# A planned attention and FFN kernel: the wait of the queries' turn, and a second set of priorities after the last global score

**Profiler page.** The page is one execution under the profiler, slowest core; times in us unless marked ns, Lnnn a source line. Parts: engine busy times, 40 slices in busy tenths (PEclk is TensorE's granted clock), DMA queues, the critical chain, the costliest instruction groups (busy, mean ns, idle before and its releaser), DMA issues.

```text
span 340.7 us, 10763 instructions
## 1 busy us (share of the span) xinstructions
PE 326.1 (96%) x4515; PEld 166.4 (49%) x4515; DVE 272.6 (80%) x733; ACT 296.1 (87%) x353; POOL 9.8 (3%) x34
## 2 busy tenths in 40 slices
PE   7999998999989999989999999999999999999975
PEld 2544554545535543445444445443445545477554
DVE  2899999999999976798986359626659959399995
ACT  1269989999999999999999999999999999975260
POOL 7300000000000000000000000000000000000000
PEclk9999999999999999999999999999999999999999
DMA  7200000000000000000000000000000100000002
GB/s 193 63 3 2 2 3 3 2 2 2 2 3 3 2 2 0 4 3 2 3 2 0 2 2 2 2 4 2 2 0 2 35 1 2 2 5 0 2 25 72
DMA packets 6677, 3.90 MB, mean 11 GB/s; under 512 B 1062, under 2 KB 6502, under 8 KB 6630
## 3 DMA queue, kind: packets, MB, share of 16 engines
q1 hardware_dynamic: 5766, 2.73, 2.9%
q10 hardware_dynamic: 864, 0.49, 0.5%
HBM read 2.17 MB, written 1.05 MB: 9 GB/s over the span
## 4 chain that ended last, share of the span: by engine, by line
PE 53%; DVE 27%; ACT 12%; issue 6%; POOL 0%; ACTq 0%; DVEq 0%; POOLq 0%
PE o_acc L1257 25%; ACT probs L1167 11%; PE scores L1217 8%; PE scores L1393 6%; PE scores L1412 2%; DVE o_sb L1617 2%; PE scores L1283 2%; PE scores L1323 2%; DVE QT_global L1680 1%; PE scores L1367 1%; DVE qs L1459 1%; DVE q_tmp L1467 1%; PE scores L1401 1%; PE scores L1353 1%; DVE att_local L1629 1%
## 5 line engine op out<-in xcount | busy, mean ns | idle before, releaser
L1167 ACT ACTIVATE probs<-scores 128x1024 f32<-128x1024 f32 (+1 forms) x297 | 270.7, 1049 | 7.3 <-PE scores L1222 4.6
L1257 PE MATMUL o_acc<-probs,Vg 128*32 128x256 f32 (+1 forms) x2304 | 144.0, 373 | 2.8 <-ACT probs L1167 1.5
L1257 PEld LDWEIGHTS o_acc<-probs,Vg 128*32 128x32 f32 x2304 | 60.6, 109 | 59.9 <-issue 23.3
L1217 PE MATMUL scores<-QT_global,KT_g 32*128 32x512 f16 (+3 forms) x640 | 53.7, 351 | 1.1 <-ACT probs L1167 0.3
L1217 PEld LDWEIGHTS scores<-QT_global,KT_g 32*128 32x128 f16 x640 | 14.2, 91 | 50.2 <-ACT probs L1167 38.6
L1283 PE MATMUL scores<-ident 128*128 128x512 f16 x133 | 33.5, 401 | 3.3 <-POOL ident L1061 1.9
L1752 DVE SCALAR_TENSOR_TENSOR h<-t_gate,scores 128x352 f32<-128x352 f32 x16 | 8.2, 513 | 27.3 <-ACT t_gate L1177 27.3
L1393 PE MATMUL scores<-wguT,xqT 128*128 128x352 f32 x64 | 26.7, 507 | 0.2
L1283 PEld LDWEIGHTS scores<-ident 128*128 128x128 f16 x133 | 12.9, 102 | 18.9 <-issue 3.9
L1757 DVE SCALAR_TENSOR_TENSOR h<-h,scores 128x352 f32<-128x352 f32 x16 | 8.3, 520 | 10.2 <-PE scores L1393 9.7
L1393 PEld LDWEIGHTS scores<-wguT,xqT 128*128 128x128 f32 x64 | 9.7, 188 | 7.1 <-issue 3.2
(11 more groups left out here) (195 smaller groups left out, 395.8 us busy)
## 6 DMA issues: line engine op xcount, KB each, us to landing
x_sb<-in_L_attn_hidden SPq DMA_DIRECT2D x4, 256.0 KB, 4.2
out<-x_sb SPq DMA_DIRECT2D x4, 256.0 KB, 2.3
rope_sb<-rope_tables ACTq DMA_DIRECT2D x1, 256.0 KB, 3.8
hq<-in_L_ffn_w_gate SPq DMA_DIRECT2D x1, 176.0 KB
hq<-in_L_ffn_w_up SPq DMA_DIRECT2D x1, 176.0 KB
wd_raw<-in_L_ffn_w_down SPq DMA_DIRECT2D x1, 176.0 KB, 4.9
l_wq_raw<-in_L_attn_l_wq ACTq DMA_DIRECT2D x1, 64.0 KB, 3.6
g_wq_raw<-in_L_attn_g_wq SPq DMA_DIRECT2D x1, 64.0 KB, 3.2
```

What stands on the lines that cost most here:

```text
L1167: nc.scalar.activation(probs[:, slot:slot + nb, 0:wide], scores[:, u["bank"]:u["bank"] + nb, 0:wide], ACT.Exp, scale=EXP_SCALE).then_inc(e ...
L1217: mm = nc.tensor.matmul(scores[:, banks[i], p.col:p.col + p.hi - p.lo], KT["global"][rows[i], p.g, 0, p.k0:p.k0 + P], qt[:, p.lo:p.hi], st ...
L1257: mm = nc.tensor.matmul(o_acc[RQ * i:RQ * (i + 1), lo:hi], v, probs[:, (RG * n + i) % RING, at:at + hi - lo], start=q.first and part == 0 ...
```

**Timings so far.**

- time, median of 3 runs: 341.67 us (341.46 to 342.3)
- the profiled execution: own time / span: 342.57 / 340.7 us
- PE busy: 326.1 us (96%), 4515 matmuls
- DVE busy: 272.6 us (80%)
- ACT busy: 296.1 us (87%), 270.7 of them exponentials (`probs`, L1167)
- granted TensorE clock: full in all 40 slices

**Task.**

```python
xn = _layernorm(x)
a = xn + global_latent_attn(rmsnorm(xn, norm1_w), ...)        # q, k, v; rope, qk_norm; causal softmax; @ wo
a = a + local_gqa_attn(rmsnorm(a, norm2_w), ...)              # the same with a window of 32 tokens
gate, y = fp4_linear(xn, w_gate), fp4_linear(xn, w_up)        # 128 -> 352, blocks of 16 rounded to FP4
f = fp4_linear(silu(gate) * y, w_down)                        # 352 -> 128
return x + a + f
```

**Change tried.**

`q_turn` waits for the step `Q_TWICE` of its rope, in the plan and in the emitted wait, where it waited for all steps of the rope. Once no global group is left to begin and all scores of those begun are issued, the plan replaces `RANK` by a second table, `RANK_TAIL`, in which the last chunk's local chain (`local_last`) has 0.28. ACT takes a step over from DVE only if it would end at most 2.93 us after DVE would. All other constants of the plan get new values, so the order of the instructions differs from the start.

```diff
-PATIENCE = {"start": 3.14, "middle": 0.11, "tail": 0.29}
-RANK = {"turns": 1.67, "between": 1.11, "post": 2.49, "final": 3, "local": 2.15, "local_last": 1.05,
-        "keys_soon": 0.49, "keys": 1.84, "ffn_late": 1.94, "ffn": 2.47, "downs_held": 1.12, "downs": 2.64,
-        "qk": 0.64, "qk_early": 2.66, "pv": 3, "pv_single": 2.98, "pv_lag": 2.6}
-SAME_MODE, SCORES_AHEAD, PV_HOLD = 1.35, 2.81, 8
-PE_LATE = 0.24
-HELP_LATE, HELP_BUSY = -0.42, 0.6
+PATIENCE = {"start": 1.06, "middle": 0.11, "tail": 0.13}
+RANK = {"turns": 1.16, "between": 0.8, "post": 2.15, "final": 2.83, "local": 2.14, "local_last": 2.33,
+        "keys_soon": 0.7, "keys": 1.81, "ffn_late": 1.99, "ffn": 3, "downs_held": 0.97, "downs": 2.14, "qk": 1.42,
+        "qk_early": 2.88, "pv": 2.84, "pv_single": 1.24, "pv_lag": 2.31}
+RANK_TAIL = {"turns": 2.6, "between": 0.5, "post": 2.95, "final": 3, "local": 0.72, "local_last": 0.28,
+             "ffn_late": 3, "ffn": 0.1, "downs_held": 1.86, "downs": 1.12, "qk": 2.3, "qk_early": 3, "pv": 0.68,
+             "pv_single": 2.96, "pv_lag": 3}
+HELP_SLOW = 2.93
+SAME_MODE, SCORES_AHEAD, PV_HOLD = 0.92, 0, 6
+PE_LATE = 0.23
+HELP_LATE, HELP_BUSY = -0.22, 1.23
...
-FFN_FROM, FFN_TO = 81.3, 202.93
-BLOCK_PACE, KEYS_LEAD = 1.51, 77.12
+FFN_FROM, FFN_TO = 76.59, 118.77
+BLOCK_PACE, KEYS_LEAD = 1.43, 97.94
...
+        self.rank = RANK
...
-            t = max(t, self.seen("DVE", ("rope", k, c)))
+            t = max(t, self.op_done.get((("rope", k, c), Q_TWICE), 1e9))
...
-            rank = RANK["qk" if self.scores_left(t) < SCORES_AHEAD else "qk_early"]
+            rank = self.rank["qk" if self.scores_left(t) < SCORES_AHEAD else "qk_early"]
...
         _, _, name, what = min(found, key=lambda x: x[:2])
+        if not self.coming["global"] and self.next_block == RG * len(self.quads):
+            self.rank = RANK_TAIL
...
-            if self.reader.get(item, "ACT") == "ACT" and len(step) > 2 and self.step_ready(item, op, "ACT") <= t and t + step[2] <= wanted + HELP_LATE:
+            if self.reader.get(item, "ACT") == "ACT" and len(step) > 2 and self.step_ready(item, op, "ACT") <= t and t + step[2] <= wanted + HELP_LATE \
+                    and t + step[2] <= max(t, self.free["DVE"]) + step[0] + HELP_SLOW:
...
-                    for signal, count in seen.item("rope", k, c):
+                    for signal, count in seen.step(("rope", k, c), Q_TWICE):
```

More of the change, by code:

```diff
@@ L549, in pe_step @@
                 single = lag < PV_HOLD and not self.part and self.next_block < RG * len(self.quads)
-                rank = RANK["pv_lag" if lag > 0.6 * RING else "pv_single" if single else "pv"]
+                rank = self.rank["pv_lag" if lag > 0.6 * RING else "pv_single" if single else "pv"]
                 found.append((rank - SAME_MODE * (self.last_mode == "pv"), ready, "pv", None))
@@ L642, in pressing @@
         if name in ("turns", "between", "post", "final"):
-            return RANK[name]
+            return self.rank[name]
         if name == "key_roots":
@@ L648, in pressing @@
         if name == "local":
-            return RANK["local_last" if item[-1] == NC - 1 or item[2:3] == (NC - 1,) else "local"]
+            return self.rank["local_last" if item[-1] == NC - 1 or item[2:3] == (NC - 1,) else "local"]
         if name == "keys":
@@ L656, in pressing @@
             held = self.place["ffn"]["u"] - item[1] + 1 >= HQ
-            return RANK["downs_held" if held else "downs"]
+            return self.rank["downs_held" if held else "downs"]
         late = self.ffn_made / self.ffn_total < (now - FFN_FROM) / (FFN_TO - FFN_FROM)
-        return RANK["ffn_late" if late else "ffn"]
+        return self.rank["ffn_late" if late else "ffn"]
     def act_step(self, t):
```

**Forecast.** The prediction took ACT and PE to bound the kernel up to about 300 us, then a serial, mostly DVE chain. It summed 341.67 - 3.5 - 1.3 = 336.9 us, between 332 and 342.

**Outcome.** Run time stayed within half a per cent, down by 0.4%.

The changed kernel takes 340.55 us (median of 14 runs, 339.91 to 341.63) against 341.77 us (14 runs, 341.41 to 342.86): the ratio is 0.996, 95% interval 0.9949 to 0.9971, or 1.2 us less. The profiled execution took 341.06 us and its span is 338.3 us, 2.4 us shorter than the span before; the two profiled executions stand 1.5 us apart by their own times, so a step of a few tenths between the two traces is not a step of the kernel.

The account below looks back on a forecast made before the run.

Parts of the forecast that it names:

- In the middle I expect no net change: Stage up to about 300 us, where ACT and PE are both full: no net change in time.
- The priorities of the tail: From 300 us on: with the local chain in front, part of the FFN's quantization slides into gaps, 3.5 us less.
- The queries' turn: Last local chain: waiting only for the queries' step, or leaving the keys' copy to DVE, gives back about 1.3 us.
- The way to slower: Exponentials: some 150 pairs each wait 0.06 us for just-in-time scores, adding 9 us, about 345.9 us; slower had chance 0.19.

**Why the prediction had the direction right and the size and the cause wrong.**

**The cause of the gain.** The kernel became 1.2 us faster (ratio 0.996) because the last global product is done 3.6 us earlier (DVE's transpose right behind it starts at 295.71 against 299.34 us in the two traces), while everything behind it, under the new priorities, takes only 1.2 us longer (42.59 against 41.36 us); the traces give the parts, their spans stand 2.4 us apart. PE no longer does two of the FFN's gate products, a local score group and eight key transposes between the last global score and the last global product. With one rank of the front half put back (that of the FFN's last transposes and products), that transpose was at 299.19 us again and the kernel took 345.22 us, 4.7 us more, with all priorities of the tail as in the change. In the orders tried the early product was needed and was not enough: with the old ranks in the tail it was as early (296.04 us) and the kernel took 345.35 us. Not all of the 3.6 us was gained: the local pieces were put off, not saved, and with them turns of queries and copies of keys that DVE did in a front where it was busy only 5.69 us of the 11.34 us ahead of the product. Behind it DVE turns queries six times in place of four and copies keys four times in place of two, while some of its copies went to ACT; its work there grew by 0.93 us.

**"In the middle I expect no net change" failed.** The stage up to about 300 us was put at nothing, argued from full busy rows: ACT 59.33 and PE 59.89 of the 60 us from 180 to 240 us. These say that the stage has no room, not that its last output can't come earlier. What is last in a full stage is decided by the order, and there the order was worth 3.6 us.

**The priorities of the tail: forecast 3.5 us less, and this step failed.** The FFN's quantization was to slide out of the last local chain into gaps. Put alone on the kernel before, the second table made it 3.7 us slower (346.09 against 342.38 us): it left three passes of the FFN's last quantization behind the local chain, and the FFN ended last; DVE also had 2.0 us more work behind the product (38.67 against 36.66 us). The local chain itself was not earlier for it (its queries' turn at 323.29 against 323.01 us). The prediction had the reason in its own numbers: DVE was idle for only 5 us of the 41 from 300 us on. The trace before puts 3.7 of these after 335 us, where only the last products and sums are left; from the last global product up to there DVE was busy for 34.4 of 35.7 us, so there was little to slide into. Nor were the pieces worth what the chain showed: with the last quantization done on 64 of its 704 columns, which leaves out part of the FFN's output, DVE had 3.6 us less work behind the product (36.66 to 33.02 us) and the kernel took only 1.6 to 1.9 us less, since the second step of the last chunk's rope then waited 1.69 us for ACT. The chain names DVE wherever DVE was busy, also where another engine would have set the pace without it. On the new front, though, the table is needed: with the old ranks in the tail the kernel took 345.35 us, 4.8 us more: the FFN's quantization then stood wholly ahead of the rope, and DVE had 2.1 us more work behind the product (39.67 against 37.59 us). Which order of the tail is good depends on the front it follows, and a loss of this size was in no term of the sum. The entry of the last local chain (`local_last`) decides nothing by itself: with 1.05 in place of 0.28 in the second table, the plan comes out in the same order (in the order as built).

The Trainium skill, Perfetto Trace Analysis, section Identifying the Most-Contended Engine, tells the reader to find the bottleneck among Vector, Scalar and GpSimd by occupancy and to optimize that engine first. Here occupancy points at DVE (34.4 of 35.7 us, against 18.1 for ACT), and less work there did shorten the kernel, but the share did not price it: 3.6 us less returned 1.6 to 1.9 us.

**The queries' turn: forecast 1.3 us less, and this step failed.** The turn was to start earlier by waiting for the queries' step alone and not for ACT's wide copy of the keys, or by having that copy on DVE. Before the change DVE did another transpose while the keys' wide copy ran on ACT, so the wait on the chain was not idle time. After the change the copy was still on ACT, and the step that the turn now waits for went to ACT itself, behind that copy (over at 321.41 us). With the old wait put back alone, the changed kernel took 340.54 us, the same, as both waits then end with that step. Kept on DVE, the step let the turn start 0.66 us earlier and the kernel took 340.55 us, again the same.

**The way to slower did not come.** With no scores wanted ahead, the exponentials were feared to wait. ACT's idle time in front of exponentials fell from 7.3 to 4.8 us in the traces, so scores made just in time did not starve it.

That the time lies in the range and on the forecast side is luck: no term of the sum was right, and the gain came from the stage that was put at nothing. The forecast gain was 4.8 us, the measured one 1.2. What stays open is how much of the gain each of the other new constants gives; only one was put back by itself, and with it the orders of the tail changed as well.

**What to carry to other kernels.**

Before counting on work to slide into gaps, look for the gaps in narrow stretches, without the last few microseconds, and ask which chain comes next once the named pieces are gone: work taken off the chain of waits need not return its length; here 3.6 us of it returned about half. Where a full stage hands over to a serial tail, look at what stands between the last input and the last output of that stage; moving unneeded work out of that place helps, but work put behind it is paid again if the tail's engine is full. Priorities of a planned order fit one another, so half of such a change can lose more than the whole gains: here either half alone lost 3 us or more against the kernel before.

**What the runs showed of the hardware.**

A copy of float16 within SBUF costs ACT much more than DVE: the same 128x1024 step (`Q_TWICE`) took 1.04 us on ACT and 0.36 to 0.43 us on DVE. The Trainium skill, ScalarE: Activation LUTs, section Rules for kernel authors, advises VectorE over ScalarE for relu, max, min, add and mul, on trn2 up to about three times faster per element in bf16 with one source; for this copy of float16 the trace points the same way, with 2.4 to 2.9 times. Still, here the slower copy on ACT cost nothing: the end did not move by it (340.55 us either way).
